# A recommender tower on one core: one-hots compared in groups of three or four chunks

**Profile.** How to read it: one execution, slowest core, us unless ns; L and a number is a source line. 1 busy time by engine, 2 the same in 40 slices (tenths; PEclk the granted TensorE clock), 3 DMA queues, 4 the chain that set the end, 5 groups by cost and what they waited for, 6 DMA issues and landing times.

```text
span 115.6 us, 3390 instructions
## 1 busy us (share of the span) xinstructions
PE 93.0 (80%) x1491; PEld 80.2 (69%) x1491; DVE 50.4 (44%) x101; ACT 59.0 (51%) x81; POOL 74.1 (64%) x78
## 2 busy tenths in 40 slices
PE   4929994999999997859999947199975794828993
PEld 4917782876888885659999745169963593727991
DVE  1099899398899999007002007001105210008020
ACT  5060799999999999700284108150403625201123
POOL 3777777777778787777776776776777774000000
PEclk9997699999999999985999976959999999999999
DMA  2799999999999999512221221221132121000000
GB/s 57 225 291 254 262 236 258 245 225 250 172 260 220 261 224 241 150 47 51 68 51 45 64 61 45 52 61 45 45 74 51 51 68 45 0 6 6 0 0 1
DMA packets 6429, 13.78 MB, mean 119 GB/s; under 512 B 2148, under 2 KB 2660, under 8 KB 6415
## 3 DMA queue, kind: packets, MB, share of 16 engines
q1 hardware_dynamic: 4206, 9.05, 32.7%
q0 software_dynamic: 2208, 4.53, 15.6%
HBM read 13.57 MB, written 0.00 MB: 117 GB/s over the span
## 4 chain that ended last, share of the span: by engine, by line
POOL 62%; issue 20%; PE 9%; DMA 4%; DVE 2%; POOLq 1%; ACT 0%
POOL emb L256 62%; PE mlp_ps L499 3%; PE gram_ps L598 2%; DMA emb<-in_tbl_dram,ids_sb 2%; DMA ids_sb<-in_ids_dram 2%; DVE pairs L326 2%; POOLq L123 1%; PE ring L560 1%; PE ring L548 1%; PE mlp_ps L548 1%; PE pairs_t_ps L511 1%; PE ring L568 0%; PE ring L463 0%; DVE packed L336 0%; ACT y_row L408 0%
## 5 line engine op out<-in xcount | busy, mean ns | idle before, releaser
L256 POOL DMA_INDIRECT emb<-in_tbl_dram,ids_sb x69 | 73.2, 1061 | 22.2 <-issue 20.7
L274 DVE TENSOR_SCALAR one_hot<-ids_all,row_of 125x512 fp32r<-125x512 int32 (+1 forms) x66 | 26.8, 474 | 6.7 <-DMA ids_all<-in_picked_ids_dram 4.0
L373 ACT COPY feat_t<-ring 128x512 f32<-128x512 f32 (+2 forms) x20 | 20.5, 1062 | 15.6 <-PE ring L463 15.6
L463 PE MATMUL ring<-identity,emb 128*128 128x128 f32 x69 | 12.4, 310 | 9.9 <-DMA emb<-in_tbl_dram,ids_sb 8.0
L485 PE MATMUL ring<-one_hot,table_hi 125*128 125x512 f32 (+1 forms) x66 | 18.2, 420 | 2.3 <-ACT table_hi L350 2.3
L326 DVE STREAM_TRANSPOSE pairs<-gram_ps 128x864 f32<-128x864 f32 x4 | 7.5, 1882 | 25.1 <-PE gram_ps L598 25.1
L598 PE MATMUL gram_ps<-feat_t 128*32 128x32 f32 x1024 | 13.1, 203 | 6.5 <-issue 6.0
L463 PEld LDWEIGHTS ring<-identity,emb 128*128 128x128 f32 x69 | 8.9, 156 | 13.0 <-DMA emb<-in_tbl_dram,ids_sb 10.6
L598 PEld LDWEIGHTS gram_ps<-feat_t 128*32 128x32 f32 x1024 | 11.3, 113 | 8.4 <-issue 7.8
L485 PE MATMUL ring<-one_hot,table_lo 125*128 125x512 f32 (+1 forms) x66 | 17.0, 400 | 0.0
L485 PEld LDWEIGHTS ring<-one_hot,table_hi 125*128 125x128 f32 x66 | 13.0, 207 | 4.5 <-ACT table_hi L350 2.6
(11 more groups left out here) (33 smaller groups left out, 64.9 us busy)
## 6 DMA issues: line engine op xcount, KB each, us to landing
table_raw<-in_tbl_dram SPq DMA_DIRECT2D x7, 448.0 KB
ids_all<-in_picked_ids_dram SPq DMA_DIRECT2D x9, 256.0 KB, 6.5
table_raw<-in_tbl_dram SPq DMA_DIRECT2D x2, 560.0 KB
emb<-in_tbl_dram,ids_sb POOLq DMA_INDIRECT x69, 5.5
w1p_sb<-in_w_pairs_dram SPq DMA_DIRECT2D x1, 702.0 KB
w_sb<-in_w_dram SPq DMA_DIRECT2D x1, 512.0 KB
table_raw<-in_tbl_dram SPq DMA_DIRECT2D x7, 52.0 KB
dense_t<-in_dense_dram SPq DMA_DIRECT2D x1, 256.0 KB, 5.8
```

Of the source, the lines that this page charges most:

```text
L256: pool.indirect_dma_start(emb[t][:, f - 1, :], None, tables[f - 1], bass.IndirectOffsetOnAxis(ap=ids_sb[:, t, f - 1:f], axis=0),).then_inc ...
L274: last = nc.vector.tensor_scalar(one_hot[:, c % SLOTS, start:], ids_all[0:TROWS, s % LOADS, start:], row_of[n][:, k:k + 1], None, ALU.is_e ...
L373: nc.scalar.copy(feat_v[:, t, :, features[0]:features[-1] + 1].rearrange("p b f -> p f b"), ring[n % RING][:, 0:len(features), :]).then_in ...
L463: last = nc.tensor.transpose(ring[n % RING][:, k, :], emb[t][:, f - 1, :], identity[:])
```

**Timings so far.**

| | before |
|---|---|
| time, median of 3 runs | 119.36 us (118.69 to 119.49) |
| span of the profiled execution | 115.6 us |
| GpSimd busy | 74.1 us (64%) |
| TensorE busy | 93.0 us (80%) |
| ScalarE busy | 59.0 us (51%) |
| VectorE busy | 50.4 us (44%) |
| chain that ended last | POOL 62%, issue 20%, PE 9%, DMA 4%, DVE 2% |
| last gather begins, and lands | 95.92 us, and 98.4 us |

**Computes.**

```python
e = jnp.stack([tbl_0[ids[:, 0]], ..., tbl_25[ids[:, 25]]], axis=1)
combined = jnp.concatenate([dense[:, None, :], e], axis=1)      # 512 x 27 x 128
z = jnp.einsum('bfd,bgd->bfg', combined, combined)[:, iu, ju]   # upper triangle, 351 a sample
h = jnp.concatenate([z, dense], axis=1)
h = jnp.maximum(h @ W_top1 + b_top1, 0.0)                       # 479 -> 512
h = jnp.maximum(h @ W_top2 + b_top2, 0.0)                       # 512 -> 256
y = h @ W_top3                                                  # 256 -> 1
```

**Patch.** A one-hot was one `tensor_scalar` for each chunk, with the chunk's row numbers as a scalar of each partition. It becomes one `tensor_tensor` for a group of three or four chunks: the ids are broadcast over the chunks, the row numbers over the samples. Tables with seven such chunks get groups of 4 and 3, the one with eight 4 and 4, the one with nine 3, 3 and 3. The 13 slots of one chunk become four slots of four chunks, and the semaphores count groups. Selections 4 to 8 and the quads of tile 1 (and the first quad of tile 2) alternate behind the last quad of tile 0. Tile 3's gathered rows take the buffer of tile 0, and GpSimd waits before them until tile 0's last quad has been transposed.

```diff
-    SLOTS = 13
+    GROUP = 4
+    SLOTS = 4
+    SIZES = [[len(range(k, n, -(-n // GROUP))) for k in range(-(-n // GROUP))] for n in MADE]
+    GROUPS = [[(sum(sizes[:g]), sizes[g]) for g in range(len(sizes))] for sizes in SIZES]
+    FIRST_GROUP = [sum(len(groups) for groups in GROUPS[:s]) for s in range(NS + 1)]
...
-        (0, 3): [("select", 4)],
-        (0, 4): [("select", 5), ("select", 6), ("select", 7), ("quad", (1, 0)), ("quad", (1, 1))],
-        (0, "gram"): [("select", 8)],
+        (0, 4): [("select", 4), ("quad", (1, 0)), ("select", 5), ("quad", (1, 1)), ("select", 6), ("quad", (1, 2)),
+                 ("select", 7), ("quad", (1, 3)), ("quad", (1, 4)), ("select", 8), ("quad", (2, 0))],
...
-        emb = [sb(f"emb{t}", [P, quads(t)[-1][-1], D]) for t in range(TILES)]
+        emb = [sb(f"emb{t}", [P, quads(t)[-1][-1], D]) for t in range(TILES - 1)]
+        emb.append(emb[0])
...
-        one_hot = sb("one_hot", [TROWS, SLOTS, BATCH], fp32r)
+        one_hot = sb("one_hot", [TROWS, SLOTS, GROUP, BATCH], fp32r)
...
             for t in range(TILES):
+                if t == TILES - 1:
+
+                    pool.wait_ge(ring_filled, turn["quad", (0, len(quads(0)) - 1)] + 1)
                 for q, features in enumerate(quads(t)):
...
-                for k in range(MADE[s]):
-                    c = before + k
-                    if c >= SLOTS:
-
-                        dve.wait_ge(one_hot_used, c - SLOTS + 1)
-                    last = nc.vector.tensor_scalar(one_hot[:, c % SLOTS, start:], ids_all[0:TROWS, s % LOADS, start:],
-                                                   row_of[n][:, k:k + 1], None, ALU.is_equal)
-                    last.then_inc(one_hot_ready, 1)
+                for g, (k, wide) in enumerate(GROUPS[s], FIRST_GROUP[s]):
+                    if g >= SLOTS:
+
+                        dve.wait_ge(one_hot_used, g - SLOTS + 1)
+                    shape = [TROWS, wide, BATCH - start]
+                    nc.vector.tensor_tensor(one_hot[:, g % SLOTS, 0:wide, start:],
+                                            ids_all[0:TROWS, s % LOADS, start:].unsqueeze(1).to_broadcast(shape),
+                                            row_of[n][:, k:k + wide].unsqueeze(2).to_broadcast(shape),
+                                            ALU.is_equal).then_inc(one_hot_ready, 1)
...
-                            rows = one_hot[:, c % SLOTS, first * P:]
+                            g, at = group_of[k]
+                            if part is table_hi and at == 0:
+                                pe.wait_ge(one_hot_ready, g + 1)
+                            rows = one_hot[:, g % SLOTS, at, first * P:]
```

More of the change, by code:

```diff
@@ L211, in load_table @@
                 if s >= LOADS:
-                    sp.wait_ge(one_hot_ready, sum(MADE[:s - LOADS + 1]))
+                    sp.wait_ge(one_hot_ready, FIRST_GROUP[s - LOADS + 1])
                     sp.wait_ge(lo_ready, s - LOADS + 1)
@@ L263, in make_one_hot @@
             def make_one_hot(s):
-                n, before = CHUNKS[s], sum(MADE[:s])
+                n = CHUNKS[s]
                 start = picked_from[s] * P
                 dve.wait_ge(ids_all_in[s % LOADS], 16 * (s // LOADS + 1))
-                for k in range(MADE[s]):
-                    c = before + k
-                    if c >= SLOTS:
-                        dve.wait_ge(one_hot_used, c - SLOTS + 1)
-                    last = nc.vector.tensor_scalar(one_hot[:, c % SLOTS, start:], ids_all[0:TROWS, s % LOADS, start:],
-                                                   row_of[n][:, k:k + 1], None, ALU.is_equal)
-                    last.then_inc(one_hot_ready, 1)
+                for g, (k, wide) in enumerate(GROUPS[s], FIRST_GROUP[s]):
[6 more added lines that the diff above has]
+                                            ALU.is_equal).then_inc(one_hot_ready, 1)
                 dve.wait_ge(hi_ready, s + 1)
@@ L466, in select @@
             def select(s):
-                n, before, first = turn["select", s], sum(MADE[:s]), picked_from[s]
+                n, first = turn["select", s], picked_from[s]
+                group_of = [(g, k - at) for g, (at, wide) in enumerate(GROUPS[s], FIRST_GROUP[s])
+                            for k in range(at, at + wide)]
                 ring_free(n)
@@ L474, in select @@
                     for k in range(CHUNKS[s]):
-                        c = before + k
                         if k < MADE[s]:
-                            if part is table_hi:
-                                pe.wait_ge(one_hot_ready, c + 1)
-                            rows = one_hot[:, c % SLOTS, first * P:]
+                            g, at = group_of[k]
+                            if part is table_hi and at == 0:
+                                pe.wait_ge(one_hot_ready, g + 1)
+                            rows = one_hot[:, g % SLOTS, at, first * P:]
                         else:
@@ L491, in select @@
                             if k < MADE[s]:
-                                last.then_inc(one_hot_used, 1)
+                                if k == MADE[s] - 1 or group_of[k + 1][0] != g:
+                                    last.then_inc(one_hot_used, 1)
                             elif k == CHUNKS[s] - 1:
```

**After the run.** Slower: a run takes 15.4% more time than it did.

| | before | after |
|---|---|---|
| time, median | 119.42 us (118.69 to 119.89) | 136.30 us (135.64 to 137.06) |
| ratio to before | | 1.154, 95% interval 1.143 to 1.165 |
| span of the profiled execution | 115.6 us | 134.2 us |
| the 69 gathers, busy | 73.2 us | 84.3 us |
| one-hots on VectorE, busy | 26.8 us (66 instructions) | 36.3 us (19 instructions) |

It is slower by 15%. The rise of 16.9 us is almost twice the 9.1 us that were forecast (128.5 us), though the time is inside the range of 122 to 138. The two spans differ by 18.6 us; 11.0 of that lie before the last gather and 7.6 behind it.

A forecast was written before the change was run, and what follows sets the result against it. The prediction took GpSimd's queue of 69 gathers to set the end, losing 14 to 22 us to held gathers in place of 8. The sum was 119.4 + 6 to 14, most likely + 9: 128.5 us, range 122 to 138.

The forecast's parts named there:

- The forecast's sum: Whole kernel: 119.4 us plus 6 to 14 us, most likely plus 9; slower by over 1% given chance 0.82.
- a gather waits for a `tensor_tensor` in progress: GpSimd's gathers: each waits until VectorE's running tensor_tensor ends, while one tensor_scalar costs it 0.4 us at most.
- 14 to 22: GpSimd's gather queue: us lost over nine tables with all one-hots as tensor_tensor, in place of 8 us before.
- 1.2 to 2.5 us a table: GpSimd's queue: loss when two or three gathers get through in a table's 5 us, where four would be undisturbed.
- The opposing case: Gathers beside one-hots: broadcast comparisons let them by, the 8 us come back, end near 112 us; faster by over 1%: 0.13.
- VectorE's longer work: VectorE: one-hots 3.9 us a table where 2.9, some 47 us with subtractions instead of 38, pieces longer than a gather's 1.25.
- the new order leaves the end alone: Interleaved quads and shared buffer: they leave GpSimd's queue as it is; no time was added for them.
- the tail of about 19 us behind the last gather: End of the kernel: about 19 us follow after the last gather begins at 95.92 us.

**Why the forecast had the mechanism and missed the size.**

The forecast was 128.5 us (122 to 138), slower; it took 136.3, 15% above the kernel before where 8% was forecast. The main cause is the one that was forecast: gathers held by VectorE's grouped one-hots account for 11.0 of the 18.6 us between the spans. The other 7.6 us come from the new order of steps, which the forecast put at nothing. The forecast's sum ended at 133.4 us (119.4 + 14); that the wider range still took in 136.3 is luck, for no term in it stands for the order.

1. **That a gather waits for a `tensor_tensor` in progress: right, and the main cause.** The gathers' queue lost 19.2 us (84.3 busy less 69 x 0.944) where it had lost 8.1; the forecast had 14 to 22, and its own 1.2 to 2.5 us a table make 11 to 22 over nine tables, so that its sum should have begun at 3 us and not at 6. Two gathers got through in each table's 5.0 us of VectorE's time, and the last gather began 11.0 us later (106.92 for 95.92). What holds a gather is the second input from SBUF. With the row numbers read from PSUM instead, and everything else kept, VectorE's one-hots took the same 36.0 us, the gathers lost 2.2 us, and the last one began at 89.98; the few that were still held stood behind subtractions, which do read two tensors from SBUF. The opposing case, that broadcast comparisons would let the gathers by, is refuted for inputs in SBUF. With grouped one-hots alone, in the order of before, the kernel took 128.7 us (ratio 1.076), and 19.4 us followed on the last gather, as before.

2. **That VectorE's longer work would cost by itself: not the cause.** With one `tensor_tensor` for each chunk VectorE's one-hots took 40.3 us, more than in groups, and the kernel 120.95 and 121.91 us in the executions compared, 1.013 of before where the change took 1.154. A gather pays for the rest of the one instruction that it meets, so the length of a piece counts, not the sum.

3. **That the new order leaves the end alone: this is the step that failed.** The forecast let the tail of about 19 us behind the last gather stand, because the order doesn't touch GpSimd's queue. It doesn't; it touches TensorE's. The tail became 27.3 us. With `tensor_scalar` put back and the new order kept, the gathers were almost as before (75.4 us) and the kernel still took 126.45 us (ratio 1.052), with 26.3 us behind the last gather; with the row numbers in PSUM and the new order, 27.0 us. With grouped one-hots in the order of before it was 19.4 us. The new order puts all selections and the quads of tile 1 ahead of tile 0's pair products, which therefore wait for 38 gathers instead of 25. They began at 72.11 us (47.07 before; 62.35 with `tensor_scalar` in the new order). From there to the end of the last quad TensorE needed 43.5 us in both of those kernels (to 115.60 and 105.84), though their last gathers began 8.9 us apart: TensorE had become the chain. With the row numbers in PSUM in the same order it needed 40.3 us (58.92 to 99.21); there tile 0's layers ran at a granted clock of 1.00 of full speed (65.2 to 71.1 us), in the change at 0.68 (78.7 to 87.1 us).

4. **The two nearly add.** Held gathers alone cost 7.6%, the order alone 5.2%, both 15.4%. What this is above the sum, 2.6 points, is hardly more than the intervals of the three ratios allow, and the spans show none of it: 10.2 and 8.7 us alone, 18.6 us together. TensorE waited 17.1 us for gathered rows in the change and 15.2 us with grouped one-hots in the order of before, but 9.1 us with `tensor_scalar` in the new order and 8.0 us before: these waits come with the held gathers, in either order. Without either, that is with grouped one-hots, row numbers in PSUM and the order of before, the kernel took 114.75 us, 3.7% less than before; VectorE's one-hots are then on the chain (28% of the span with the subtractions).

5. **Left open.** With both undone, what is left of the change (slots by group, shared buffer) took 121.06 us beside 119.78 in the median, and 117.46 in its one execution compared, beside 118.58 to 119.78; a price of about 1% isn't excluded. Of the tail's 7.6 us, about 2 lie behind the last quad (18.6 us for 16.7). There part of a layer ran longer (1.22 us for four products that took 0.71 before): TensorE's granted clock was 0.68 of full speed on the mean from 121.4 to 126.8 us, where it was 1.00 in the same work before (103.6 to 108.2 us). Why less was granted there is open: TensorE had stood still for 2.4 us just ahead of it, but for 2.1 us before as well, where the clock didn't fall.

**What to carry to other kernels.**

Where GpSimd's gathers are on the path, look at what VectorE runs beside them: a gather waits for the end of a VectorE instruction with two SBUF inputs, so keep such instructions short, or read one of the inputs from PSUM. When a queue sets the end, don't take the tail behind it as fixed: a change of order can make another engine late and put the chain there, so follow each engine from its last wait. A part of a change that is put at nothing because it leaves one engine's queue alone needs the same question for every other engine.

**What the runs showed of the hardware.**

- The same comparison takes VectorE as long with one input from PSUM as with both from SBUF: 36.0 and 36.3 us for 19 instructions. The 69 gathers beside it took 67.3 and 84.3 us.
- The holding is one-sided as far as these rows show. VectorE's groups of four took 2.30 us on the mean in the change, where they held gathers, and 2.28 us with the row numbers in PSUM, where gathers began in their midst.
- A held gather gets in between two `tensor_tensor` that follow on each other without a gap: in the 5.0 us rhythm of the change each held one waited for one instruction only.
- Behind TensorE's longest wait its products ran slower too. In the change the granted clock was 0.62 of full speed on the mean from 37 to 45 us, behind TensorE's wait of 7.0 us for rows (its two levels are 1.2 and 2.4 GHz), and the high half of the next selection took 3.17 us, where the one behind it took 1.83. The stretch, in the windows of the kernel after (length; busy time and instructions of each engine; clock, DMA share, GB/s):

```profile
37.00:45.00 8.00, 6.37 (x22) 5.09 (x23) 0.30 (x1) 3.04 (x4) 5.97 (x7) 0.62 0.34 71
```
